# Expert stage: who issues the row loads, how far ahead, and when a row buffer is given back

**Profiler page.** How to read it: one execution, slowest core, us unless ns; L and a number is a source line. 1 busy time by engine, 2 the same in 40 slices (tenths; PEclk the granted TensorE clock), 3 DMA queues, 4 the chain that set the end, 5 groups by cost and what they waited for, 6 DMA issues and landing times.

```text
span 720.0 us, 11926 instructions
## 1 busy us (share of the span) xinstructions
PE 626.4 (87%) x3187; PEld 445.1 (62%) x3205; DVE 597.5 (83%) x925; ACT 259.4 (36%) x677; POOL 525.2 (73%) x450
## 2 busy tenths in 40 slices
PE   6999999999999998998976207999999999939994
PEld 5788888878877787877865103444444444418883
DVE  2799999999997998998999535897888788826994
ACT  2225354343533342534232313333333333312554
POOL 3687878769898989898985744776666666537771
PEclk9999999999999999999987558999999999968998
DMA  6220200212113122121045245777876777759952
GB/s 212 81 74 17 86 30 15 89 33 93 59 37 106 35 58 90 53 95 52 23 175 169 91 131 132 194 197 188 190 195 179 196 185 203 179 200 386 337 204 88
DMA packets 86926, 92.84 MB, mean 129 GB/s; under 512 B 45229, under 2 KB 69549, under 8 KB 85838
## 3 DMA queue, kind: packets, MB, share of 16 engines
q1 hardware_dynamic: 72958, 59.75, 29.4%
q0 software_dynamic: 8816, 27.21, 11.7%
q10 hardware_dynamic: 5088, 5.12, 2.1%
HBM read 49.50 MB, written 33.24 MB: 115 GB/s over the span
## 4 chain that ended last, share of the span: by engine, by line
POOL 33%; issue 24%; PE 23%; DMA 7%; DVE 7%; SPq 3%; ACT 1%; POOLq 1%; DVEq 0%; ACTq 0%
PE ps_s L511 13%; POOL sprod L851 12%; POOL routed_g L917 6%; POOL routed_x L804 4%; POOL w_raw L929 3%; POOL w_lo L865 3%; DVE ps_o L1101 2%; POOL w_raw L907 2%; DMA xtok<-w_raw 2%; PE ps_q L546 2%; PE ps_kv L558 2%; DMA routed_g<-vprod,row_id 1%; POOL rstd L861 1%; POOL row_id L908 1%; SPq L458 1%
## 5 line engine op out<-in xcount | busy, mean ns | idle before, releaser
L851 POOL TENSOR_TENSOR sprod<-qt,kv 128x4096 f32<-128x4096 f32 (+1 forms) x32 | 222.3, 6948 | 33.9 <-ACT kv L711 28.4
L511 PE MATMUL ps_s<-sprod,eye 128*128 128x256 f32 x1024 | 235.5, 390 | 10.8 <-POOL sprod L851 10.7
L511 PEld LDWEIGHTS ps_s<-sprod,eye 128*128 128x128 f32 x1024 | 198.5, 196 | 44.8 <-POOL sprod L851 13.7
L1101 DVE TENSOR_REDUCE ps_o<-vprod 128x256 f32<-128x4096 f32 x32 | 141.3, 4417 | 0.0
L1044 DVE TENSOR_TENSOR vprod<-ps_p,kv 128x4096 f32<-128x4096 f32 x32 | 141.3, 4415 | 0.0
L917 POOL DMA_INDIRECT routed_g<-vprod,row_id x71 | 71.1, 1002 | 32.6 <-issue 15.6
L804 POOL DMA_INDIRECT routed_x<-x,posi x60 | 60.0, 999 | 27.8 <-POOL x L821 12.6
L683 ACT COPY ot<-ps_t 128x256 f32<-128x256 f32 x32 | 11.9, 372 | 165.6 <-PE ps_t L530 130.0
L907 POOL TENSOR_TENSOR w_raw<-kv,w_raw 128x256 bf16<-128x256 f32 x47 | 32.0, 680 | 35.4 <-ACT w_raw L750 34.9
L929 POOL TENSOR_TENSOR w_raw<-sprod 128x512 f32<-128x512 f32 x32 | 39.9, 1268 | 8.9 <-DMA sprod<-routed_g 7.6
L609 PE MATMUL ps_kv<-w_hi,xtok 128*128 x94 | 25.2, 388 | 15.8 <-DMA xtok<-w_raw 15.7
(11 more groups left out here) (228 smaller groups left out, 1190.9 us busy)
## 6 DMA issues: line engine op xcount, KB each, us to landing
sprod<-routed_g SPq DMA_DIRECT2D x32, 512.0 KB, 6.7
w_raw<-in_w_dram SPq DMA_DIRECT2D x8, 1024.0 KB, 5.1
kv<-routed_x SPq DMA_DIRECT2D x47, 129.0 KB, 2.7
xtok<-in_x_dram SPq DMA_DIRECT2D x32, 128.0 KB, 2.1
sprod<-in_b_dram SPq DMA_DIRECT2D x8, 512.0 KB, 5.9
out_dram<-vprod ACTq DMA_DIRECT2D x8, 512.0 KB, 3.4
xt<-in_xT_dram SPq DMA_DIRECT2D x31, 128.0 KB, 2.2
routed_x<-pad SPq DMA_DIRECT2D x11, 129.0 KB, 3.5
```

Source lines behind the costliest of these rows:

```text
L511: mm = pe.matmul(ps_s[:, 0:HG], eye[:], sprod[:, b, k], start=(k == 0), stop=(k == DH - 1))
L851: pool.tensor_tensor(sprod[:, b, d0:DH].rearrange("p d (h g) -> p d h g", h=H), qr, kr, ALU.mult).then_inc(sprod_ready, 1)
L1101: dve.tensor_reduce(osum, vprod[:], AX.X, ALU.add).then_inc(norm_step, 1)
```

**Starting point.**

| what | value |
|---|---|
| time, median of 3 runs | 721.05 us (717.91 to 721.93) |
| the profiled execution: its own time, its span | 721.77 us, 720.0 us |
| TensorE matmuls busy | 626.4 us (87%) |
| VectorE busy | 597.5 us (83%) |
| GpSimd busy | 525.2 us (73%) |
| ScalarE busy | 259.4 us (36%) |
| row loads, 129 KB each, issue to landing | 2.7 us |
| transposing transfers, issue to landing (min, median, max, from 455 us on) | 2.5, 3.0, 5.2 us |

**Computes.**

```python
gate_scores = softmax(einsum('btd,ed->bte', x, Wg))
topk_val, topk_idx = top_k(gate_scores, 2)
topk_val = topk_val / (topk_val.sum(-1, keepdims=True) + 1e-9)
comb = (one_hot(topk_idx, 8) * topk_val[..., None]).sum(-2)
for e in range(8):
    h = einsum('btd,hd->bth', x, W1[e]) + b1[e]      # 256 -> 1024
    a, b = split(h, 2, axis=-1)
    g = a * sigmoid(b)
    out = out + (einsum('bth,dh->btd', g, Wo) + bo) * comb[..., e:e+1]
x = layernorm(x + out)
```

**Modification.** Row loads move from SyncE to ScalarE. ScalarE issues the loads of blocks 0 to 4 ahead of its first slot, and in slot s that of block s+4. A small ScalarE copy takes the last two words of each row into a new tile `meta` with 16 places, and VectorE reads the gate weight there. A row buffer is loaded anew when the three readers of its block (`meta`, the low part, the row number) are done, not when the scatter has landed. SyncE keeps the transposing transfers. ScalarE takes over the waits for the scattered rows at the start of the stage.

```diff
--- before.py
+++ after.py
@@ -177,6 +177,7 @@
         tab_end = sb("tab_end", [P, E], I32)
         pad = sb("pad", [P, D + PADS + 1])
         row_id = sb("row_id", [P, 11], U32)
+        meta = sb("meta", [P, 16, 2])
 
 
         CH = HID // P
@@ -191,7 +192,7 @@
         rstd3 = sb("rstd3", [P, 2, GT])
 
 
-        XR, XS = 11, 4
+        XR, XS, AHEAD = 11, 4, 4
         sprod_all = sprod[:].rearrange("p b d n -> p (b d n)")
         vprod_all = vprod[:].rearrange("p a g -> p (a g)")
         b1 = sprod_all.rearrange("p (e n) -> p e n", e=E)
@@ -280,6 +281,7 @@
         wo_in, wo_hi_done, wo_lo_done = sem("wo_in"), sem("wo_hi_done"), sem("wo_lo_done")
         x_hi_done, x_lo_done = sem("x_hi_done"), sem("x_lo_done")
         twin_ready = sem("twin_ready")
+        meta_set = sem("meta_set")
         tab_mm = sem("tab_mm")
         hidden_ready, gate_biased, lin_biased = sem("hidden_ready"), sem("gate_biased"), sem("lin_biased")
         sig_ready, g_ready = sem("sig_ready"), sem("g_ready")
@@ -442,13 +444,6 @@
             sp.wait_ge(table_step, TAB)
 
             def block_slot(m, j, steady):
-                b, jb, live, past = block_of(m, j, 0, steady)
-                if live:
-                    if past(XR):
-                        g_out_done(sp, b - XR)
-                    src = sp.value_load(tab_row[0:1, bass.ds(b, 1)], min_val=0, max_val=ROWS - BR)
-                    sp.dma_start(xrow[b % XR], routed_x[bass.ds(src, BR)]).then_inc(xrow_in[b % XR], 16)
-
                 b, jb, live, past = block_of(m, j, 2, steady)
                 if live:
                     sp.wait_ge(x_hi_done, b + 1)
@@ -738,9 +733,23 @@
             act.activation(warm[:], mhalf[:], ACT.Sigmoid)
             pad_tails(act, 1)
             act.wait_ge(w2_in, 16 * LATE_LOADS)
+            act.wait_ge(tails_padded, 16 * (E + NB - USED))
+            for s in range(TOPK):
+                for n in range(GT):
+                    act.wait_ge(sent[s][n], 16 * NG)
             act.wait_ge(table_step, TAB)
 
             def block_slot(m, j, steady):
+
+                at = m * 3 + j
+                for b in range(AHEAD + 1) if at == 0 else [at + AHEAD]:
+                    if b < NB:
+                        if b >= XR:
+                            act.wait_ge(meta_set, b - XR + 1)
+                            act.wait_ge(x_lo_done, b - XR + 1)
+                            act.wait_ge(row_id_set, b - XR + 1)
+                        src = act.value_load(tab_row[0:1, bass.ds(b, 1)], min_val=0, max_val=ROWS - BR)
+                        act.dma_start(xrow[b % XR], routed_x[bass.ds(src, BR)]).then_inc(xrow_in[b % XR], 16)
 
                 b, jb, live, past = block_of(m, j, 1, steady)
                 if live:
@@ -748,6 +757,9 @@
                     if past(XS):
                         act.wait_ge(xts_in[b % XS], 16 * (b // XS))
                     act.copy(xsplit[:, b % XS, 0:D], xrow[b % XR][:, 0:D]).then_inc(x_hi_done, 1)
+                    if past(16):
+                        act.wait_ge(g_ready, b - 15)
+                    act.copy(meta[:, b % 16], xrow[b % XR][:, D:XW]).then_inc(meta_set, 1)
                 b, jb, live, past = block_of(m, j, 4, steady)
                 if live:
                     act.wait_ge(gate_biased, b + 1)
@@ -1181,9 +1193,10 @@
                     dve.tensor_tensor(lin[:], lin[:], bias(0), ALU.add).then_inc(lin_biased, 1)
                     dve.wait_ge(sig_ready, b + 1)
                     dve.wait_ge(lin_biased, b + 1)
+                    dve.wait_ge(meta_set, b + 1)
                     if past(4):
                         g_out_done(dve, b - 4)
-                    dve.scalar_tensor_tensor(out=grow[:, b % 4], in0=lin[:], scalar=xrow[b % XR][:, D + 1:XW], in1=sig[:, jb],
+                    dve.scalar_tensor_tensor(out=grow[:, b % 4], in0=lin[:], scalar=meta[:, b % 16, 1:2], in1=sig[:, jb],
                                              op0=ALU.mult, op1=ALU.mult).then_inc(g_ready, 1)
                     if b % 2 == 1 and b // 2 < T:
                         t = b // 2
```

**Outcome.** The edit saved 0.61% of the run time.

The changed kernel takes 715.61 us (median of 13 runs, 712.58 to 719.01) against 721.05 us (13 runs, 717.91 to 724.61): ratio 0.9939, 95% interval 0.9920 to 0.9959. The profiled execution's span fell from 720.0 to 713.7 us.

The account below looks back on a forecast made before the run. TensorE paces the expert stage at about 2.6 us a block, held up by transposed rows from a nearly as slow SyncE. About 7.5 us back less 1.5 at the start: net 6, 721 to 715 us, range 709 to 723.

Parts of the forecast that it names:

- The gain in the stage: Expert stage: freeing SyncE of load and register read brings back about 7.5 of TensorE's 8.4 us idle from 490 us on.
- The start: Start of the expert stage: ScalarE issues five loads before its first copy, so the first block starts some 1.5 us later.
- Net 6 us: Whole kernel: most of 8.4 us back, say 7.5, against a start 1.5 us later; 721 - 6 = 715 us.
- The lead of four blocks: Expert stage: rows landed four blocks ahead; the load's landing, 2.7 us, was said to stand in the chain delaying transfers.
- The early give-back: Row buffers in the expert stage: earlier release is needed for the four-block lead and gains nothing else.
- ScalarE had the room: ScalarE in the expert stage: with load, register read and small copy it needs 2.35 us a block, under 2.6.
- The way to a slower time: ScalarE's sigmoids come late, costing 0.1 us a block over 71 blocks; about 725 us; slower by over 0.5% given 0.14.

**Why the prediction was right, and where its terms were not.**

**The main cause.** Before, SyncE's time was what spaced TensorE's blocks: it issued transposing transfers 2.77 us apart on average while TensorE needs 2.59 us for a block, and TensorE's blocks came every 2.76 us. Before, a transfer was issued 2.0 us (median) after its data were ready, that is, after GpSimd had done the low part of the block's rows; after the change 0.06 us. With the row load and its register read on ScalarE, SyncE waits for data in 62 of 71 slots and TensorE's blocks come every 2.65 us, so that all of them together take 189.1 instead of 196.6 us. The kernel before with the engine of the row loads changed and nothing else took 710.4 us against 718.9 us of the kernel before beside it, ratio 0.9882. The changed kernel with two register reads a slot added on SyncE, and no transfer, took 724.4 us against 719.2 us: SyncE's slot was 2.80 us, and TensorE's blocks were 2.78 us apart.

**How a slot of SyncE is read.** One slot of the kernel before, from the chain of waits (start us, us, what):

```profile
562.34 1.12 SPq L458
...
563.51 0.27 SPq L449
...
563.81 0.16 SPq L449
...
564.24 0.35 SPq L450
...
564.70 5.88 DMA xtok<-w_raw
```

Transposing issue (it began at 562.17), register read, bounds, load issue, and the next transposing issue 2.53 us after the last, with no wait between. This is one of the shorter slots, and it leaves 0.06 us to TensorE's 2.59; the mean of 2.77 leaves none. The register read varies from 0.27 to 0.73 us, and with it the slot. None of this counts as busy time in the page; it shows as the spacing of a queue's issues. The Trainium skill, page "DMA: Bandwidth & Descriptors", section "Issuing engines are not separate DMA queues", says that starting transfers from several engines saves only the sequencer's time to initiate them, "which is usually small relative to the DMA itself". The runs agree that this time is what was saved; here it is not small, about 1.4 us a slot beside a landing of 2.7 us, and it was on the path.

**The gain in the stage was sized right.** The prediction put SyncE's slot as the pacemaker behind TensorE's waits and said that 7.5 us come back; TensorE's blocks together are 7.5 us shorter. It was taken from the 8.4 us of waits from 490 us on. By the starts of the blocks, the first 19 blocks gained 1.0 us and the rest, from about 490 us on, 6.5 us; the idle column of the groups shows 5.4 us of that (8.4 before, 3.0 after). So part of the agreement is luck: the prediction expected nearly all of the 8.4 us back and left out the earlier blocks.

**The start was mis-sized.** The prediction charged 1.5 us because ScalarE issues five loads before its first copy. Six stand there, since the second slot's load comes ahead of the first copy too, and each takes about 1.07 us with its register read: the copy starts 5.7 us after the first load's issue, where it started 2.3 us after it before. From the first load to the first matmul it is 10.6 us against 6.7, so 3.9 us. With the first ten loads spread over six slots this was 6.6 us, and that kernel took 711.4 us against 719.2 us.

**That the sum came out is luck.** Net 6 us were predicted, 7.5 less 1.5. In the profiled executions it is 7.5 less 3.9, which is 3.6, plus two differences that the prediction did not have: 0.9 us before the first load and 1.7 us behind the last block. The first of these lies ahead of all that the change touches, except that ScalarE too then waits for the scattered rows (SyncE's own wait for them stays). What lies behind the last block varied between 83.7 us (engine changed alone) and 86.6 us (before) over the kernels, and no run isolates why. Each is from one execution of a kernel whose executions lie up to 6.7 us apart. The medians differ by 5.4 us, and the ratio of 0.9939 makes it 4.4 us.

**The lead of four blocks was credited wrongly.** The prediction named the landing of the rows, 2.7 us, as standing in the same chain, and counted landed rows as part of the gain. The trace of the kernel before says otherwise, here for block 31:

```profile
515.78 0.68 POOL L907 TENSOR_TENSOR w_raw<-res,w_raw 128x256 bf16<-128x256 f32 x1
...
518.64 1.25 SPq L458 DMA_TRANSPOSE xtok<-w_raw  x1
```

The first row is the block's low part, done at 516.46, and the second its transposing transfer, which was issued 2.2 us later, when SyncE came to it. Over blocks 5 to 66 the median of this delay was 2.0 us. With the loads back on SyncE, four blocks ahead and with the early give-back, the kernel took 726.0 us against 719.2 us, and with the engine changed and no lead at all 710.4 us against 718.9 us.

**The early give-back was judged right.** The prediction said of the early give-back (a row buffer is loaded anew once its readers are done, not its block's scatter) that it only makes the lead possible. With the lead kept and the give-back undone the kernel took 746.6 us against 718.9 us, because ScalarE then waits for scatters that took 3.9 and 5.4 us to land where the trace was read, with its sigmoids queued behind. With neither lead nor give-back it took 710.4 us. So two of the change's three parts gain nothing together and cost the late start.

**ScalarE had the room.** The way to a slower time, sigmoids coming late by 0.1 us a block, did not occur. ScalarE's busy time rose from 8.12 to 9.30 us in 20 us, and in the changed kernel it still waited 70.9 us over the stage for VectorE's biases, 1 us a block.

**What to carry to other kernels.**

A queue that issues transfers is an engine with a slot time of its own: add up the issues, register reads and waits between two of its transfers and set the sum beside the pacemaker's period, since no busy share shows it. When it is close, move the issue to an engine that has time, and try that alone before adding lead or buffers: here the move alone gave 1.2% and the whole change 0.6%. Loads issued ahead of a pipeline's first step delay that step by their issue time; start with no more than the first step's landing hides.

**What was not expected.**

- The same register read took a median of 442 ns on SyncE (267 to 732) and 302 ns on ScalarE (276 to 802), and the transposing issue on SyncE fell from a median of 1253 to 1190 ns once the row loads were gone, which on SyncE is another 0.06 us a slot:

```profile
L449 SPq TENSOR_LOAD <-tab_row x64: 267/442/732, 440.4 to 614.5; - x64
```

```profile
L751 ACTq TENSOR_LOAD <-tab_row x62: 276/302/802, 443.0 to 605.4; - x62
```

The Trainium skill, page "DMA: Bandwidth & Descriptors", section "Latency and other measured facts", gives about 600 ns as the floor of a `tensor_load`, without saying from which memory; here the table lies in SBUF. The trace has 267 ns at the least for the load itself, and 0.5 us with the 0.16 us and the gaps behind it; the measurement decides.

- The wait that the profile names for SyncE's row load before, a scatter landing (7.2 us in 19 waits), was none. For example, block 42's load at 543.41 us needed the scatter of block 31, issued at 527.91; the transfer named was issued at 538.89, and is that of block 35, on the same semaphore. GpSimd's program issues block 35's scatter only when that of block 31 has landed, so the load's condition was met by then. The same holds for every block from 11 on: its load began at least 2.2 us after the scatter of the block seven before it was issued. The kernel with the same wait on ScalarE lost nothing by it.

- After the change three gaps of about 1 us are left in TensorE's cadence, before blocks 20, 34 and 48 (3.8, 3.6 and 3.6 us from block to block instead of 2.59). Their transposing transfers had been issued 5.7, 6.1 and 5.4 us before the matmuls that waited for them, where the median landing in the kernel before was 2.9 us. The same three blocks were late in the kernel before, but not with the engine changed alone (2.59, 2.71 and 2.59 us from block to block). Why these is open.

- Before, TensorE's waits were not spread evenly. From 490 us on, 7.8 us of them came ahead of blocks 27, 34, 41, 48, 55, 62 and 69, every seventh, by their distance from the block before less 2.59 us. The transposing transfers of these blocks landed 3.9 to 5.2 us after their issue began (block 48's took 5.9 us by the chain of waits shown above, 3.05 us of it the issue), where the median is 2.9 us. In the median a transfer was issued 3.9 us ahead of its block's first matmul before the change and 5.1 us after it. So the mean pace was SyncE's, since TensorE cannot take blocks faster than their transfers are issued. That its slots used up TensorE's margin block by block, and that a late landing then showed it, is argued from these figures and was not tested apart; why every seventh lands late is open.
